# Two weight streams of a feed-forward stage issued by ScalarE in place of SyncE

## What was changed

Two of the three weight streams of `phase2_C` are issued by ScalarE: the gate half of w1, and w2. The value half of w1 stays on SyncE. No buffer, size or wait rule is altered.

```diff
@@ -905,7 +905,7 @@
             S.dma("sp", sla[:].rearrange("p (kc f) -> p kc f", kc=8)[:, :, 0:wk],
                   src[:, :, k * 128:k * 128 + wk],
                   reads=[dbuf["w1s"]], writes=[slab])
-            S.dma("sp", slg[:].rearrange("p (kc f) -> p kc f", kc=8)[:, :, 0:wk],
+            S.dma("act", slg[:].rearrange("p (kc f) -> p kc f", kc=8)[:, :, 0:wk],
                   src[:, :, HID + k * 128:HID + k * 128 + wk],
                   reads=[dbuf["w1s"]], writes=[slgb])
             pa, pab = ps_f[4 + (k % 2) * 2], ps_fb[4 + (k % 2) * 2]
@@ -931,7 +931,7 @@
         for fk in range(PAIRS):
             wk = min(128, HID - fk * 128)
             sl2, sl2b = w2sl[fk % 2]
-            S.dma("sp", sl2[0:wk, :], dr["w2s"][l, fk * 128:fk * 128 + wk, :],
+            S.dma("act", sl2[0:wk, :], dr["w2s"][l, fk * 128:fk * 128 + wk, :],
                   reads=[dbuf["w2s"]], writes=[sl2b])
             for c in range(NKC):
                 S.op("pe", lambda e, fk=fk, c=c, wk=wk, sl2=sl2: e.matmul(
```

## The computation

```python
def _layer(x, wqkv, qs, ksc, wo, lg, lb, w1, b1, w2, b2):
    ...                       # token shift, windowed attention
    x = x + o @ wo
    h = shift_token(x)
    h = (h - mu) / jnp.sqrt(var + 1e-05) * lg + lb
    h = h @ w1 + b1           # 1024 -> 2 * 2730
    a, g = jnp.split(h, 2, axis=-1)
    h = a * jax.nn.gelu(g, approximate=False)
    x = x + h @ w2 + b2       # 2730 -> 1024
    return x
xn = _layernorm(x)
s = _L0_attn_ref(xn, ...)     # band attention with no softmax, then layernorm
g = _silu(two _layer calls on xn)
x = x + s * g
```

## Where the time went without the edit

| | |
|---|---|
| time, median of 2 runs | 7397.9 us (7369.3 to 7426.5) |
| profiled execution | 7349.9 us, span of its slowest core 7348.3 us |
| spans of the cores | 7273.2 to 7348.3 us |
| PE busy | 4775.1 us (65%) |
| ACT busy | 1754.7 us (24%) |
| DVE busy | 1464.8 us (20%) |
| POOL busy | 806.6 us (11%) |
| chain that ended last | PE 44%, DMA 18% (w1 slabs 8%, w2 slabs 6%) |

### Its profile

One profiled execution on the slowest core, in us unless ns is written; L12 is line 12 of the kernel. 1 busy time (PEld: TensorE's weight loads), 2 busy tenths in 40 slices (PEclk: granted clock), 3 DMA queues, 4 the chain that ended last, 5 costly groups with the idle time before them and its releaser, 6 DMA issues.

```text
span 7348.3 us, 65765 instructions; the slowest of 8 cores (7273.2 to 7348.3 us)
## 1 busy us (share of the span) xinstructions
PE 4775.1 (65%) x16434; PEld 1671.5 (23%) x16434; DVE 1464.8 (20%) x3079; ACT 1754.7 (24%) x3193; POOL 806.6 (11%) x749
## 2 busy tenths in 40 slices
PE   0005677777787777776777777777777775555544
PEld 0001122222222222222222222222222222222222
DVE  1121222222111111111222222111111111111222
ACT  1012333444300000002343344300000002232333
POOL 1002101010111111111111110111111110111111
PEclk9997666666888888887666666789898987777666
DMA  9962100000244444442000010244444442223222
GB/s 129 123 128 57 27 28 23 30 27 18 52 94 92 92 93 95 94 97 63 26 28 28 23 32 19 43 95 97 95 96 95 98 95 84 89 90 102 83 84 83
DMA packets 967498, 522.91 MB, mean 71 GB/s; under 512 B 759774, under 2 KB 882768, under 8 KB 964480
## 3 DMA queue, kind: packets, MB, share of 16 engines
q1 hardware_dynamic: 942720, 423.70, 24.1%
q0 software_dynamic: 5984, 57.25, 6.0%
q10 hardware_dynamic: 18432, 37.76, 1.7%
HBM read 541.61 MB, written 71.29 MB: 83 GB/s over the span
## 4 chain that ended last, share of the span: by engine, by line
PE 44%; DMA 18%; issue 8%; POOL 8%; ACT 8%; DVE 8%; another core or an unknown queue 4%; SPq 1%; ACTq 0%; DVEq 0%; POOLq 0%
DMA w1sl<-w1s 8%; PE ps_f L769 6%; PE ps_f L918 6%; DMA w2sl<-w2s 6%; PE ps_f L914 5%; PE ps_f L937 5%; PE ps_f L735 4%; PE ps L1189 3%; PE ps_f L678 3%; POOL tmp L893 2%; PE ps_f L704 2%; POOL tmp L890 2%; PE ps_f L825 2%; DMA qksl<-wqks 2%
## 5 line engine op out<-in xcount | busy, mean ns | idle before, releaser
L914 PE MATMUL ps_f<-h2n,w1sl 128*128 128x512 bf16 (+1 forms) x2816 | 1151.1, 409 | 383.4 <-DVE h2n L896 325.6
L918 PE MATMUL ps_f<-h2n,w1sl 128*128 128x512 bf16 (+1 forms) x2816 | 1155.0, 410 | 130.6 <-DMA w1sl<-w1s 108.2
L937 PE MATMUL ps_f<-ffn,w2sl 128*128 128x512 bf16 (+1 forms) x2816 | 679.4, 390 | 183.4 <-DMA w2sl<-w2s 173.7
L752 ACT ACTIVATE pT<-ps_f,neg_m,rk_all 128x128 bf16<-128x128 f32 (+1 forms) x960 | 569.2, 618 | 815.6 <-DVE ps_f L743 341.4
L922 ACT ACTIVATE gel<-ps_f,b1g_col 128x512 bf16<-128x512 f32 x352 | 242.0, 688 | 1656.5 <-PE ps_f L918 1656.5
L769 PE MATMUL ps_f<-pT,vaug 128*65 128x512 bf16 x960 | 540.3, 581 | 26.8 <-DVE qT L602 10.5
L926 DVE SCALAR_TENSOR_TENSOR ffn<-ps_f,b1a_col,gel 128x512 bf16<-128x512 f32 x352 | 264.2, 750 | 1280.8 <-ACT gel L922 1220.2
L914 PEld LDWEIGHTS ps_f<-h2n,w1sl 128*128 128x128 bf16 (+1 forms) x2816 | 287.2, 102 | 870.4 <-issue 658.0
L735 PE MATMUL ps_f<-qT,kT 64*128 64x128 bf16 (+1 forms) x960 | 390.8, 410 | 140.7 <-ACT pT L752 80.2
L1189 PE MATMUL ps<-p3xnT,p3ws 128*128 128x512 bf16 x1024 | 311.8, 463 | 236.6 <-DMA p3ws<-wqs 122.1
L890 POOL TENSOR_TENSOR tmp<-y,a_bc 128x512 f32<-128x512 bf16 x128 | 147.8, 1154 | 2613.2 <-ACT a_bc L880 2517.3
(11 more groups left out here) (167 smaller groups left out, 4220.2 us busy)
## 6 DMA issues: line engine op xcount, KB each, us to landing
w1sl<-w1s SPq DMA_DIRECT2D x672, 256.0 KB, 3.9
w2sl<-w2s SPq DMA_DIRECT2D x336, 256.0 KB, 2.7
qksl<-wqks SPq DMA_DIRECT2D x512, 64.0 KB, 1.9
p3ws<-wqs SPq DMA_DIRECT2D x256, 128.0 KB, 2.6
p3vs<-wqs SPq DMA_DIRECT2D x128, 256.0 KB, 3.2
w1s<-w POOLq DMA_DIRECT2D x16, 1365.0 KB, 165.6
p1x<-x SPq DMA_DIRECT2D x32, 512.0 KB, 57.3
vsl<-wqks SPq DMA_DIRECT2D x128, 128.0 KB, 2.2
```

What stands on the lines that cost most here:

```text
L752: e.activation(out=pT[jt][0][:, a:b], in_=bank[:, 0:b - a], func=AF.Exp, bias=neg_m[0][:], scale=rk_all[0][:, jtg * 8 + h:jtg * 8 + h + 1]),
L914: S.op("pe", lambda e, kc=kc, wk=wk, sla=sla, pa=pa: e.matmul(out=pa[0:wk, :], lhsT=sla[:, kc * 128:kc * 128 + wk], rhs=h2n[kc][0][:], sta ...
L918: S.op("pe", lambda e, kc=kc, wk=wk, slg=slg, pg=pg: e.matmul(out=pg[0:wk, :], lhsT=slg[:, kc * 128:kc * 128 + wk], rhs=h2n[kc][0][:], sta ...
L937: S.op("pe", lambda e, fk=fk, c=c, wk=wk, sl2=sl2: e.matmul(out=ps_f[c][:], lhsT=sl2[0:wk, c * 128:(c + 1) * 128], rhs=ffn_sb[fk][0][0:wk, ...
```

## A guess before measuring

The prediction took each up-projection pair to become one serial chain through ScalarE's gelu and the gate slab's load: 5.5 us x 336 pairs + 56 us = 1900 us more, 9300 us, 8 times in 10 between 8700 and 9850.

## On the chip

Change in run time: +27.6%.

The changed kernel took 9355.3 us (median of 11 runs, 9341.7 to 9369.3) against 7341.3 us before (10 runs beside them): ratio 1.276, 95% interval 1.273 to 1.279. The profiled execution has a span of 9353.7 us on its slowest core, 2005.4 us longer than the one before.

The account below looks back on a forecast made before the run.

Parts of the forecast that it names:

- The path of a pair is TensorE's: Up projection before the change: sixteen matmuls, 3.45 us, bound a pair; nothing waits for the gelu; a pair takes 4.3 us.
- That the prefetch would be lost: Up projection: gate slab k+1 stands behind gelu k, making each pair one chain; at full clock 4.0 x 336 = 1340 us more.
- A pair of 8.3 us at full clock: Up projection: matmuls 3.45, semaphore 0.2, gelu 0.69 and slab load about 4.0 us in sequence, where a pair cost 4.3.
- The clock as a second term: Up projection: a gap of nearly 5 us per pair may lower TensorE's clock; at 0.50 throughout, a pair takes 11.7 us.
- The mixture of 9.8 us: Up projection: a pair taken between full clock (8.3 us) and clock 0.50 (11.7 us), 5.5 us more in each of 336.
- 3.5 us at the start of each down projection: Down projection: the first two slabs wait for the last gelu, about 3.5 us in each of 16 chunks, 56 us.
- Nothing pays it back: Whole kernel: nothing off the path offsets the added time, since the end does not wait for the other transfers there.
- The strongest way to the other side: Up and down projection: parallel queues remove slab waits of 108 and 174 us, giving 7150 us; over 2% faster given 0.02.

## Looking back

### Why the prediction was right

The prediction gave 9300 us with a range of 8700 to 9850; the kernel took 9355.3 us, 1.276 times the time before. The main cause is the order of ScalarE's program. The load of the gate slab of pair k+1 (a pair is the sixteen matmuls on one value slab and one gate slab of w1) stood behind the gelu of pair k, which waits for the last matmul of pair k, so the slab could not be fetched during pair k: TensorE's wait for gate slabs grew from 108.2 to 1473.5 us, and a pair from 4.45 to 10.25 us. With the gate load still issued by ScalarE, but placed ahead of the gelu and two pairs early, the kernel took 7382.6 us.

That the number is off by only 55 us is in part luck. The prediction added 1900 us to the 7397.9 us of two early runs; the difference measured is 2014 us, on 7341.3 us. The added time was 6% too small, and the base was 57 us too high.

- **The path of a pair is TensorE's, 3.45 us of matmuls, and a pair takes 4.3 us.** The 4.3 us was read from the distance of the loads and is right (4.35 us on cores 0 to 3 of the profiled execution, 4.45 on core 6, whose 26 issues over 56.2 us are 4.5 us a pair). The path is not TensorE's alone, and the prediction does not say what the other 0.9 us are. Two pairs share one round of matmuls, 0.45 us of issues, a load of 4 to 6 us and the next matmuls, 8.37 us in one such round of the trace. The change takes one pair out of the round. Because the pair was taken from a measured distance, the sum did not suffer.
- **That the prefetch would be lost, in 336 pairs.** Right, and it is nearly all, with the fall of the clock that it brings: 5.80 us x 336 = 1948 us of the 2005 us by which the profiled spans differ (5.88 us a pair on cores 0 to 3). With the gate stream alone moved to ScalarE the kernel took 9273.2 us; with the w2 stream alone, 7375.7 and 7397.0 us.
- **A pair of 8.3 us at full clock: 3.45 + 0.2 + 0.69 + 4.0.** The sum was 0.3 us too high, and one term was wrong. The 0.69 us of the gelu is not in the chain: the trace shows the load issued 0.07 us after the gelu starts (2343.05 and 2342.98), not after it ends. Here a load behind an activation waits for what the activation waits for, not for its run. With matmuls on resident data filling the wait, so that the clock stayed at 1.00, the pair was 8.03 us. One pair of that kernel reads: 3.41 us from the first gate matmul to the end of the last, 0.19 us to the gelu, 0.07 us to the load, 4.10 us of load, and 0.24 us from landing to the next matmul, which the prediction left out. The first matmul of a pair needs only the value slab and runs inside the wait.
- **The clock as a second term.** Right in kind and too small in size. TensorE idled 4.4 us in each pair, and the granted clock of the stretch was 0.66, where it had been 0.91 on core 6 and 0.97 to 0.98 on cores 0 to 3; matmuls started 0.43 us apart (1.2 GHz) for most of a pair. The prediction put a pair at 9.8 us, 1.5 us above its full-clock sum; the measured 10.25 us is 2.2 us above the 8.03 us at full clock. Filling the wait with sixteen extra matmuls took about 730 us off the kernel, though it added 5376 matmuls: that is the clock's share. The mixture of 9.8 us was a choice between the two clocks and not worked out. The Trainium skill, "TensorE: Matmul & The Clock Gate", section "HAM oscillation — how this bites in real kernels", describes a loop whose waits for DMA send the clock back to half before every tile. This trace agrees, with 0.66 for a wait of 4.4 us in each pair.
- **3.5 us at the start of each down projection, 56 us.** Near: 3.46 us x 16 = 55 us against core 6 of the kernel before, 4.4 us x 16 = 71 us on cores 0 to 3, and some 65 us more than before with the w2 stream alone on ScalarE, where TensorE idled 3.84 us for the first slab.
- **Nothing pays it back.** Right: the two terms make 2003 us of 2005. A pair was predicted 5.5 us longer and became 5.80 us longer, 5.88 us on cores 0 to 3: a sum at full clock that was 0.3 us too high made up for part of a clock term that was 0.7 us too small.
- **The strongest way to the other side, two queues in parallel for 7150 us.** It would have needed ScalarE to run ahead, and it didn't. Even with the order mended, the pair was 4.31 us where it had been 4.35 (cores 0 to 3), while the landings from ScalarE took 4.5 us. TensorE's idle time ahead of gate matmuls fell from 130.6 to 15.4 us, but that ahead of value matmuls rose from 383.4 to 507.9 us. The second queue has next to nothing to give here. The Trainium skill, "DMA: Bandwidth & Descriptors", section "Issuing engines are not separate DMA queues", says that loads from any issuer share the same engines and that a second issuer saves only the time of issuing. The mended kernel agrees: 0.04 us a pair is all that came of the second queue.

### What to carry to other kernels

Before a load is moved to another engine, read that engine's program in order and ask what the instruction ahead of the load waits for: a load behind an operation that consumes pair k can't prefetch pair k+1. More buffers would not alter that as long as the order stays (this follows from the order; no run here changed the number of buffers). If a compute engine has to issue it, put the load for the buffer just released ahead of the operation that waits for the same event. Where a wait of some microseconds enters a loop on TensorE, add the clock to the price of the wait: here 2.2 us a pair on top of 3.6 us. And ask of the kernel before how many pairs share one round of load and matmuls: here it was two, and a move that leaves one costs nearly half a round more for each pair.

### What the runs showed of the hardware that was not expected

- A DMA issue behind an activation in ScalarE's program does not wait for the activation to end: it came 0.07 us after its start, in the median of 44 gelus of the changed kernel, while the activation ran for 0.69 us. In the other order the gelu did wait for the issue: the issue took 0.46 us, and the gelu started 0.62 us after it began.
- Idle TensorE time can cost more than useless work. Sixteen extra matmuls a pair, 5376 in all, made the kernel about 730 us faster, since the granted clock in the up projection rose from 0.66 to 0.98. A wait of 0.95 us was still left in each pair, and the clock did not fall for it.
